# Gated h transposed inside the third piece, other PSUM banks for the first transposed rows of W, and uneven pieces for the last token tile

### What does this kernel compute?

```python
x = x + tanh(g_xattn) * (fake_quant(layernorm(x)) @ fake_quant(ctx))      # ctx: 1024 x 1024 per batch
n = layernorm(x)
base = n @ W_base.T + b_base                       # 1024 outputs
gate = softmax(n @ W_gate.T)                       # 8 experts
thr  = sigmoid(n @ W_thr + b_thr) * 0.125
w = relu(gate - thr); w = w / sum(w)               # (0/0 -> 0)
h = einsum('nd,erd->ner', n, A_w)                  # 8 x 16 = 128 values for each token
moe = einsum('ner,ne,eor->no', h, w, B_w) * 2
out = x + tanh(g_ffn) * (base + moe)
```

### What was edited?

Three edits. (1) In tiles 1 to 7, `flip_hw(t)` is issued behind step k = 1 of piece 2 instead of ahead of piece 2; moe(t, (0, 1)) stays behind k = 4; tile 0 is as it was. (2) The banks of the late groups are another list: late[1], late[2] and late[3] go to banks 1, 2 and 7 instead of 3, 7 and 4, and the groups behind them rotate through 3, 4, 5 from late[4] on; PE waits for x1_part = 6 instead of 7 ahead of late[1]. (3) The last tile's pieces have 452, 452 and 258 columns (314, 452 and 258 of them outputs); the other tiles keep 388, 388 and 386.

```diff
@@ -51,9 +51,16 @@
-    piece = [(i * step, min((i + 1) * step, WC)) for i in range(NP)]
-
-    outp = [(max(GP - a, 0), max(a - GP, 0), b - max(a, GP)) for a, b in piece]
+    LAST = 258
+    last_step = (WC - LAST) // (NP - 1)
+
+    def pieces_of(t):
+        w = last_step if t == T - 1 else step
+        return [(i * w, WC if i == NP - 1 else (i + 1) * w) for i in range(NP)]
+
+    def outputs_of(t):
+
+        return [(max(GP - a, 0), max(a - GP, 0), b - max(a, GP)) for a, b in pieces_of(t)]
@@ -95,7 +102,7 @@
         elif key in late:
-            i = (5, 3, 7, 4, 5, 3, 4, 5, 3, 4, 5, 3, 4, 5)[late.index(key)]
+            i = (5, 1, 2, 7, 3, 4, 5, 3, 4, 5, 3, 4, 5, 3)[late.index(key)]
@@ -1024,10 +1031,10 @@
-            def combined(t, i, weights=(), middle=None):
+            def combined(t, i, weights=(), inside=None):
 
                 j = t % 2
-                a, b = piece[i]
+                a, b = pieces_of(t)[i]
@@ -1039,8 +1046,8 @@
-                    if middle and k == KT // 2:
-                        middle()
+                    if inside and k in inside:
+                        inside[k]()
@@ -1104,7 +1111,7 @@
             flip_ln(0)
             flip_weight(late[0])
-            pe.wait_ge(x1_part, NH * MT - 1)
+            pe.wait_ge(x1_part, NH * MT - 2)
             flip_weight(late[1])
             flip_weight(late[2])
@@ -1134,13 +1141,12 @@
                 combined(t, 1)
-                flip_hw(t)
                 if t == 0:
+                    flip_hw(t)
                     pe.wait_ge(flip_read, read_no[late[11]] + 1)
-                if t == 0:
                     combined(t, 2, late[12:])
                 else:
-                    combined(t, 2, middle=lambda: moe(t, (0, 1)))
+                    combined(t, 2, inside={1: lambda: flip_hw(t), KT // 2: lambda: moe(t, (0, 1))})
                 moe(t, (0, 1, 2) if t == 0 else (2,))
```

More of the change, by code:

```diff
@@ L330, in _ @@
                 else:
-                    for i, (_, c, n) in enumerate(outp):
+                    for i, (_, c, n) in enumerate(outputs_of(t)):
                         sp.wait_ge(out_part, NP * t + i + 1)
@@ L759, in finish @@
                 dve.wait_ge(xb_ready, t + 1)
-                for i, (a, c, n) in enumerate(outp):
+                for i, (a, c, n) in enumerate(outputs_of(t)):
                     dve.wait_ge(base_part, NP * t + i + 1)
@@ L1056, in moe @@
                 for i in pieces:
-                    a, c, n = outp[i]
+                    a, c, n = outputs_of(t)[i]
                     o = bank[3 * j + i][:, a:a + n]
```

### Where does the old version spend its time?

The page is one execution under the profiler, slowest core; times in us unless marked ns, Lnnn a source line. Parts: engine busy times, 40 slices in busy tenths (PEclk is TensorE's granted clock), DMA queues, the critical chain, the costliest instruction groups (busy, mean ns, idle before and its releaser), DMA issues.

```text
span 183.4 us, 2896 instructions
## 1 busy us (share of the span) xinstructions
PE 173.0 (94%) x1058; PEld 150.5 (82%) x1058; DVE 112.8 (62%) x281; ACT 90.6 (49%) x123; POOL 71.9 (39%) x89
## 2 busy tenths in 40 slices
PE   4869999989999998999899999999999999999993
PEld 4755446568899998999864479999999999999992
DVE  1999895989588988978852673583351351351331
ACT  2399914665987938194810106160970970820300
POOL 3560024921001395299868787045500500500400
PEclk9999999999999999999999999999999999999999
DMA  6999999999030332065040000006209008002003
GB/s 223 307 390 386 390 410 405 363 395 380 33 116 0 119 110 118 0 118 172 12 135 29 0 0 0 4 0 114 114 0 228 4 0 229 2 4 114 2 0 114
DMA packets 19934, 25.39 MB, mean 138 GB/s; under 512 B 11207, under 2 KB 12615, under 8 KB 19920
## 3 DMA queue, kind: packets, MB, share of 16 engines
q1 hardware_dynamic: 19906, 25.21, 40.6%
q10 hardware_dynamic: 14, 0.00, 0.0%
HBM read 18.39 MB, written 4.19 MB: 123 GB/s over the span
## 4 chain that ended last, share of the span: by engine, by line
PE 67%; DVE 17%; ACT 5%; DMA 4%; issue 3%; POOL 2%; DVEq 0%; ACTq 0%; POOLq 0%
PE bank L913 14%; PE bank L1035 13%; PE bank L1037 13%; PE bank L1036 13%; DVE st L654 5%; DVE q L689 2%; PE bank L995 2%; DMA q1T<-q 2%; PE bank L971 2%; DMA xs<-in_x_dram 2%; PE bank L1061 2%; PE bank L1060 2%; PE bank L1059 2%; DVE WTl L722 1%; ACT WTh L502 1%
## 5 line engine op out<-in xcount | busy, mean ns | idle before, releaser
L1035 PE MATMUL bank<-WTh,lnTh 128*128 128x388 f32 (+1 forms) x192 | 67.2, 350 | 0.0
L1037 PE MATMUL bank<-WTh,lnTl 128*128 128x388 f32 (+1 forms) x192 | 65.1, 339 | 0.0
L1036 PE MATMUL bank<-WTl,lnTh 128*128 128x388 f32 (+1 forms) x192 | 65.0, 338 | 0.0
L1035 PEld LDWEIGHTS bank<-WTh,lnTh 128*128 128x128 f32 x192 | 36.2, 189 | 0.3
L1036 PEld LDWEIGHTS bank<-WTl,lnTh 128*128 128x128 f32 x192 | 36.2, 189 | 0.0
L1037 PEld LDWEIGHTS bank<-WTh,lnTl 128*128 128x128 f32 x192 | 36.1, 188 | 0.0
L430 POOL TENSOR_TENSOR xs<-xs,tb 128x1024 f32<-128x1024 f32 x8 | 19.3, 2408 | 39.8 <-ACT xs L484 39.8
L913 PE MATMUL bank<-q,q1T 128*128 128x512 bf16 x128 | 30.3, 379 | 0.2 <-DVE q L689 0.2
L424 POOL TENSOR_TENSOR xs<-xs,colbc 128x512 f32<-128x512 f32 x14 | 18.0, 1313 | 15.9 <-DVE xs L708 11.1
L913 PEld LDWEIGHTS bank<-q,q1T 128*128 128x128 bf16 x128 | 12.1, 98 | 14.3 <-DVE q L689 0.6
L654 DVE BATCH_NORM_STATS2 st<-xs 128x6 f32<-128x512 f32 x32 | 20.7, 681 | 4.2 <-DMA xs<-in_x_dram 4.2
(11 more groups left out here) (102 smaller groups left out, 230.7 us busy)
## 6 DMA issues: line engine op xcount, KB each, us to landing
xs<-in_x_dram SPq DMA_DIRECT2D x8, 512.0 KB, 7.3
landing<-in_ctx_dram SPq DMA_DIRECT2D x8, 512.0 KB, 10.8
ring<-in_ctx_dram SPq DMA_DIRECT2D x8, 512.0 KB, 6.8
out_dram<-xs SPq DMA_DIRECT2D x7, 512.0 KB, 2.9
ring<-in_L_ffn_W_base_dram SPq DMA_DIRECT2D x4, 512.0 KB, 13.2
landing<-in_L_ffn_W_base_dram SPq DMA_DIRECT2D x4, 512.0 KB, 15.9
ring<-in_L_ffn_A_w_dram SPq DMA_DIRECT2D x1, 512.0 KB, 12.8
ring<-in_L_ffn_B_w_dram SPq DMA_DIRECT2D x1, 512.0 KB, 6.5
```

The lines of the kernel that those rows point to most:

```text
L1035: mm(o, hi, WTh[:, k, a:b], start=(k == 0), stop=False, skip_group_check=True)
L1036: mm(o, hi, WTl[:, k, a:b], start=False, stop=False, skip_group_check=True)
L1037: ins = mm(o, lo, WTh[:, k, a:b], start=False, stop=(k == KT - 1), skip_group_check=True)
```

### How fast was the old version?

| | us |
|---|---|
| median of 3 runs | 186.85 (185.35 to 187.31) |
| the profiled execution | 185.18 |
| its span, first to last instruction | 183.4 |
| mean granted TensorE clock | 1.000 |
| PE busy | 173.0 (94% of the span) |
| DVE busy | 112.8 (62%) |
| ACT busy | 90.6 (49%) |
| POOL busy | 71.9 (39%) |
| PE waiting for DVE at L1050 | 1.2 in 2 waits |

### Did it help?

The kernel now needs 1.1% less time.

| | before | after |
|---|---|---|
| median of 6 runs each, us | 186.66 (185.35 to 187.95) | 184.34 (183.93 to 185.28) |
| ratio after/before, 95% interval | | 0.9892 (0.9854 to 0.9930) |
| the profiled execution, us | 185.18 | 184.05 |
| its span, us | 183.4 | 182.3 |

The changed kernel is faster by 1.1% (interval 0.7 to 1.5%). The profiled execution, forecast at 183.9, took 184.05.

What follows compares the result with a forecast made beforehand. PE was taken as the only bound from 107 to 180 us, with stalls earlier; 0.37 + 0.68 + 0.01 + 0.13 + 0.10 = 1.29 us off 185.18 gave 183.9 profiled. The median was predicted at 185.2, range 183.6 to 186.9.

Steps and rivals of the forecast that it cites:

- Tile 0 (0.37): Late groups of tile 0: with the new banks the tile ends 0.37 us earlier, bounds 0 and 0.75.
- only part arrives: Rival: tile 0 ends as before, 0.9 us gained in all, 184.3 on the profiled execution; chance 0.14.
- Edit 1 (0.68): flip_hw in tile 1: moved behind six matmuls, its 0.68 us stall goes; flip_hw(2) stays at 87.83.
- The rival in which tile 2's waits shrink too: Tile 0 passes on 0.75 us in full, tile 2's low parts come 0.38 earlier: 1.66 us, 183.5; chance 0.12.
- the coupling that the prediction named: Tiles 0 to 2: what tile 0 gives ACT and DVE (0.37 us) ends at the later-issued flip_hw(1).
- Cover in tile 4: moe in tile 4: hwTl comes 1.06 us later, at 133.7, moe at 134.28, leaving 0.6 us of cover.
- the 1.06 us stand until the end: Behind flip_hw(2): PE stays 1.06 us earlier to the end, as the only bound.
- The tail (0.23): Behind the last matmul: the last addition takes 0.13 us less and the last store 0.10 less.
- the last store, 0.10 taken: Last tile's store, 129 KB for 193: between 0.3 us longer and 0.6 shorter, taken as 0.10 shorter.
- Weight loads: Rival, last tile's narrow piece: loads bind 258-column matmuls, 27 cost 1.9 us more, 185.8, no gain; chance 0.09.
- The most likely case: Whole kernel: the forecast itself, 0.7% faster, within one hundredth (1.87 us); chance 0.55.
- the case given 0.22: Whole kernel: faster by over 1%; chance 0.22, against 0.70 for within 1% and 0.08 for slower.

Runs made afterwards that it cites:

- e2_banks: The kernel before with edit 2 alone (new banks of the late groups, wait for x1_part = 6); ratio to the kernel before 0.9975.
- e5_k2: The changed kernel with flip_hw behind step k = 2 of piece 2, moe still behind k = 4; ratio to the kernel before 0.9968.
- e7_split: The changed kernel with flip_hw behind k = 0 in tiles 1 and 3 to 7, k = 2 (moe k = 5) in tile 2; ratio to before 0.9917.
- e10_last150: The changed kernel with last-tile pieces of 506, 506 and 150 columns; ratio to the kernel before 0.9998.
- e8_split_bank7: e7_split with late[7] flipped into bank 7 and the groups behind it rotating 3, 4, 5; ratio to the kernel before 0.9883.
- e3_last: The kernel before with edit 3 alone (last tile's pieces of 452, 452 and 258 columns); ratio to the kernel before 0.9982.
- e1_flip: The kernel before with edit 1 alone (flip_hw behind k = 1 of piece 2 in tiles 1 to 7); ratio to the kernel before 0.9954.
- a3_all: The changed kernel again, nothing altered; ratio to the kernel before 0.9926.
- b2_same: The kernel before again, nothing altered; ratio to the kernel before 1.0009.
- a2_all: The changed kernel again, nothing altered, on the chip of the single edits; ratio to the kernel before 0.9898.

### Why was the prediction right, and where a term was mis-sized?

- *Tile 0 (0.37).* Right. Piece 0 started at 39.91 relative (39.8 was forecast), late[7] and not late[6] waited, to 45.16 (45.15), and flip_hw(0) went at 54.35 (54.4). e2_banks alone gives 0.35 to 0.45. The rival that only part arrives needed flip_hw(0) to stay at 54.73: it fell.
- *Edit 1 (0.68).* Right, in its mechanism and its size. flip_hw(1) has no idle time and stands at 71.77 (71.77), flip_hw(2) at 87.74 (87.8), and the first product of batch 1, which has no record, was due behind the last matmul of moe(2) at 92.66 in the trace, 92.5 relative (92.6). The rival in which tile 2's waits shrink too needed the flip of tile 2 earlier than 87.5; the lowest of three executions is 87.59. Of the coupling that the prediction named, the singles show both halves: banks alone, tile 2 is 0.36 earlier; flip alone, 0.17 later.
- *Cover in tile 4.* Right. hwTl ended at 132.50 + 0.29 = 132.79 and moe went at 133.44, no wait: 0.65 us of cover, 0.6 forecast. In the last tile 176.53 and 176.82, 0.29 for 0.2.
- *What stalls behind tile 2: missed, and it cost little by luck.* The prediction followed DVE to the transposed tile of first_half and said that the 1.06 us stand until the end. It left out the other user of the same rounding, POOL's column additions and the sum behind them. In the changed kernel they are already at the edge:

```profile
94.26 5.48 POOL L420 TENSOR_TENSOR colacc<-colacc,q 128x512 f16<-128x512 f16 x4 [0.63 <-DVE q L696]
```
```profile
99.14 0.81 PE L920 MATMUL bank<-q,q1T 128*128 128x512 bf16 x3
99.88 0.38 PE L986 MATMUL bank<-colacc,ones_h 128*128 128x512 f16 x1
```

  POOL ends at 99.74; three products allow the sum at 99.79, and it goes at 99.88. The loss is 0.09 us: PE's lead over the kernel before, relative, falls from 1.15 at the end of tile 2 (93.63 against 92.48) to 1.07 at the start of tile 3 (107.70 against 106.63). Any further gain or delay in tiles 1 and 2 meets this wait first, as e5_k2 and e7_split did. The expectation of e5_k2 was blind to it in the same way; that of e7_split named the column sums as a condition and put their cover at 0.1 us.
- *A small cost not counted.* Within a piece, the matmuls from the one before the flip to the second behind it take 0.02 us more than ahead of the piece; the lead falls from 1.07 to 0.98 from tile 3 to tile 7.
- *The tail (0.23): mis-sized.* Measured over all executions it is 3.48 and 3.57 before and 3.05 to 3.13 with edit 3: 0.43 us. The addition gave what was worked out (0.62 to 0.48, 0.14). Of the 0.43, 0.06 is no gain: PE's work is the same, and a last matmul of 258 columns starts that much nearer to PE's end (its row is 0.28 for 0.34). That leaves 0.37 for the 0.23 of the sum. The mis-sized term is the last store, 0.10 taken, "near the no-change end": 0.43 - 0.14 - 0.06 = 0.23 lies between the addition and the store's landing. Its row says the same: 2.0, 2.1, 2.1 and 2.2 us in the four executions with 193 KB and 1.9 in all nine with 129 KB. The one execution that the prediction read, 2.0, was the shortest of the four. The prediction's estimate by the Trainium skill (DMA: Bandwidth & Descriptors, Anatomy of one DMA), 0.15 us for the 64 KB, is nearer; but that section is about DMAs that GpSimd issues, these stores are issued by SP, and their rows (2.1 on average, and 1.9) lie 0.35 and 0.4 us below its sum of 2.0 us and the bytes. In the profiled execution PE's end came 0.99 us earlier for 1.06 (0.93 by the start of the last matmul), and the tail gave 0.29 behind it for 0.23: the two errors cancel, and the closeness of the sum, 1.28 to 1.29, flatters its parts.
- *Weight loads.* The rival fell in this change: 258 columns are 0.12 us apart. But it is a true limit for narrower pieces, as e10_last150 shows with 150 columns.
- *The percentage.* The most likely case was put at 0.7%, within one hundredth; measured was 1.1%, just outside, the case given 0.22. The account of the microseconds was right: 1.3 by the profiled pair and 1.5 by the means from the anchor to the end, and 1.29 forecast. What was too large was the way from the profiled execution to the median: the forecast added 1.3 us (183.9 to 185.2), and the changed kernel's median lies 0.3 above its profiled execution (184.34, 184.05). The kernel before has 1.5 there (186.66, 185.18). Its profiled execution has the earliest anchor of all fourteen, so it was a lucky one, and its own gap to the median was read as a property of all kernels. That the median still fell inside the range is owed to the width of the range.

### What carries over to other kernels?

Moving an engine's waiting instruction behind independent work gains the work moved, less what its followers then come late; where the same resource is waited for again later, count the account at the second place, and give each place its own position in the queue. Follow every reader of what is moved, the slow engine's too: here the next bound was an accumulation on POOL that no wait of the profile before showed, because it ended just in time. Uneven pieces shorten a tail as long as the narrow piece costs by its columns; measure the floor first.

### What did the runs show of the hardware?

**A DVE row can contain a wait for POOL.** The rounding of L696 (128x1024, bfloat16 from uint8) takes 0.68 us while POOL is idle (L689 at 94.37 in the kernel before), and up to 1.25 when it starts during one of POOL's additions. In the changed kernel, and in e8_split_bank7, where POOL runs 0.25 later under it (DVE's row above POOL's row in each):

```profile
93.39 0.79 DVE L696 TENSOR_SCALAR q<-q2u 128x1024 bf16<-128x1024 uint8 x1
...
91.23 2.40 POOL L420 TENSOR_TENSOR colacc<-colacc,q 128x512 f16<-128x512 f16 x2 [0.63 <-DVE q L696]
```
```profile
93.18 1.25 DVE L696 TENSOR_SCALAR q<-q2u 128x1024 bf16<-128x1024 uint8 x1
...
91.48 2.40 POOL L420 TENSOR_TENSOR colacc<-colacc,q 128x512 f16<-128x512 f16 x2 [0.63 <-DVE q L696]
```

POOL ends at 93.63 and 93.88, DVE's instruction at 94.18 and 94.43: 0.55 us behind it both times, whenever it began (also in e5_k2, 94.78 and 95.33, and e7_split, 94.60 and 95.15). So POOL's end, and not DVE's start, set when the rounding was done. The Trainium skill (SBUF — State Buffer, Who interferes with whom) says that DVE in a two-port mode and GpSimd share a pair of ports that one of them holds alone, the other being blocked; these rows agree. It goes the other way too. When the next rounding starts together with an addition, DVE has its 0.68 us, and POOL's row has 1.72, where a like addition by itself has 1.17 (at 78.95). In the changed kernel:

```profile
94.29 0.68 DVE L696 TENSOR_SCALAR q<-q2u 128x1024 bf16<-128x1024 uint8 x1
...
94.26 1.72 POOL L420 TENSOR_TENSOR colacc<-colacc,q 128x512 f16<-128x512 f16 x1 [0.63 <-DVE q L696]
```

These 0.55 us lie in the very chain that the second column sum waits for. Whether moving the rounding would give them back was not tried.

**The start of this kernel spreads by 1.4 us.** The anchor lies at 38.48 to 38.72 in four executions (before, e3_last, the changed one, e1_flip), at 39.28 in a3_all, and at 39.39 to 39.85 in the nine others, b2_same among them. From 13 to 19 us the granted clock was 1.00 in the first five and 0.72 in the nine: in b2_same, it was at 0.50, the 1.2 GHz level, from 14 to 17 us and back at 2.4 GHz at 18. PE had stood nearly idle from 11 to 13 us in both kernels shown (busy 0.22 and 0.47 of 2 us). The changed kernel, and b2_same (columns as above):

```profile
11.00:12.00 1.00, 0.30 (x3) 0.04 (x1) 0.93 (x4) 1.00 (x1) 0.66 (x3) 1.00 1.05 406
12.00:13.00 1.00, 0.17 (x3) 0.17 (x4) 1.00 (x4) 1.00 (x2) 0.74 (x1) 1.00 1.07 410
...
15.00:16.00 1.00, 1.00 (x11) 0.56 (x10) 0.89 (x3) 1.00 (x2) 0.00 (x0) 1.00 1.05 385
```
```profile
11.00:12.00 1.00, 0.00 (x0) 0.00 (x0) 0.93 (x5) 0.76 (x1) 0.60 (x3) 1.00 1.04 403
12.00:13.00 1.00, 0.22 (x4) 0.22 (x5) 1.00 (x4) 1.00 (x2) 0.79 (x1) 1.00 1.05 404
...
15.00:16.00 1.00, 1.00 (x7) 0.49 (x5) 0.73 (x2) 1.00 (x2) 0.00 (x0) 0.50 1.06 391
```

That the lower clock makes the later anchor was not tried. All nine executions with it have a late anchor, but so has a3_all, at 39.28 with a clock of 1.00, so it can't be the only cause. With the spread lying ahead of every edit, two profiled executions can differ by 1.4 us for no reason of theirs, about as much as the whole change is worth. The 1.1 us between the spans of the first two executions are the 1.3 behind the anchor less 0.18 of it. The timed gains, 2.3 us by the first medians and 1.4 to 1.9 on one chip, have intervals that hold the 1.5 us of the traces. Among the timed executions with a mean granted clock of 0.991 or less alone, the mean of the kernel before is 186.4 on both chips, and that of the changed kernel 184.8 (a2_all) and 185.1 (a3_all): 1.6 and 1.3 us, about what the traces have. Whether edits also change how often the lower clock comes stays open.
